# Moving a shared expert's down projection into the final pass of a transformer layer on 8 cores

**Trace summary.** How to read it: one execution, slowest core, us unless ns; L and a number is a source line. 1 busy time by engine, 2 the same in 40 slices (tenths; PEclk the granted TensorE clock), 3 DMA queues, 4 the chain that set the end, 5 groups by cost and what they waited for, 6 DMA issues and landing times.

```text
span 2096.1 us, 26841 instructions; the slowest of 8 cores (2040.1 to 2096.1 us)
## 1 busy us (share of the span) xinstructions
PE 1594.3 (76%) x11613; PEld 946.7 (45%) x11668; DVE 687.1 (33%) x937; ACT 568.1 (27%) x768; POOL 348.6 (17%) x464
## 2 busy tenths in 40 slices
PE   4989959999985797866998877856877478874820
PEld 1434425555542343322447555535565365643610
DVE  2545636676762444000232010111111210211158
ACT  1213348888880111000001202112112212122110
POOL 2200010000000003100101212253123521244100
PEclk9999979999997898978999989856999589975965
DMA  9899979999999705999669998718995298935854
GB/s 145 137 172 109 103 111 112 115 114 113 115 114 215 111 33 91 100 125 117 109 112 178 202 215 187 201 41 158 213 188 188 32 187 216 217 97 84 206 203 180
DMA packets 71669, 296.86 MB, mean 142 GB/s; under 512 B 36464, under 2 KB 36848, under 8 KB 47536
## 3 DMA queue, kind: packets, MB, share of 16 engines
q0 software_dynamic: 60048, 263.56, 73.9%
q1 hardware_dynamic: 11504, 31.59, 4.5%
HBM read 578.29 MB, written 96.99 MB: 322 GB/s over the span
## 4 chain that ended last, share of the span: by engine, by line
PE 48%; DMA 25%; ACT 8%; DVE 6%; another core or an unknown queue 6%; issue 4%; POOL 3%; POOLq 0%; DVEq 0%; SPq 0%; ACTq 0%
PE pd L920 8%; ACT F L979 6%; DMA Ygt<-y1d,idxall 6%; DMA gu<-wgu 5%; PE pQ L694 5%; PE pG L891 5%; PE AOps L767 4%; PE pU L900 4%; PE pd L862 4%; PE pc L788 3%; PE Sps L738 3%; DMA wd<-wdn_b 3%; PE pG L820 3%; DMA xown<-xt 2%
## 5 line engine op out<-in xcount | busy, mean ns | idle before, releaser
L1410 DVE TENSOR_TENSOR hT<-gs,pU 128x512 bf16<-128x512 bf16 x121 | 83.2, 688 | 702.8 <-PE pU L900 515.9
L979 ACT ACTIVATE F<-Sps 128x1024 bf16<-128x1024 f32 x288 | 288.5, 1024 | 55.7 <-PE Sps L745 55.7
L1001 ACT ACTIVATE gs<-pG 128x512 bf16<-128x512 f32 x143 | 85.4, 597 | 799.3 <-PE pG L891 492.2
L920 PE MATMUL pd<-wd,hT 128*128 128x0 bf16 x1936 | 225.4, 262 | 72.5 <-DMA wd<-wdn,spidx 37.8
L891 PE MATMUL pG<-ygT,gu 128*128 128x0 bf16 x1936 | 216.4, 261 | 80.0 <-issue 42.0
L900 PE MATMUL pU<-ygT,gu 128*128 128x0 bf16 x1936 | 203.1, 250 | 29.4 <-issue 29.4
L891 PEld LDWEIGHTS pG<-ygT,gu 128*128 128x128 bf16 x1936 | 166.6, 106 | 95.3 <-DMA gu<-wgu 33.3
L920 PEld LDWEIGHTS pd<-wd,hT 128*128 128x128 bf16 x1936 | 116.3, 100 | 183.2 <-DMA wd<-wdn,spidx 38.3
L767 PE MATMUL AOps<-F,VA 128*128 128x512 bf16 (+3 forms) x768 | 174.8, 330 | 18.3 <-ACT F L979 3.7
L900 PEld LDWEIGHTS pU<-ygT,gu 128*128 128x128 bf16 x1936 | 163.4, 103 | 55.9 <-issue 34.1
L738 PE MATMUL Sps<-QTA,KTA 70*128 70x512 bf16 (+3 forms) x768 | 174.4, 329 | 12.3 <-DMA QTA<-qx_b 12.3
(11 more groups left out here) (188 smaller groups left out, 1593.6 us busy)
## 6 DMA issues: line engine op xcount, KB each, us to landing
gu<-wgu POOLq DMA_DIRECT2D x85, 1024.0 KB
wdn_b<-wdn POOLq DMA_DIRECT2D x32, 1408.0 KB, 50.9
wd<-wdn_b POOLq DMA_DIRECT2D x32, 1408.0 KB
wgu_b<-wgu POOLq DMA_DIRECT2D x14, 1024.0 KB, 51.2
gu<-wgu_b POOLq DMA_DIRECT2D x14, 1024.0 KB
wqT<-wqt POOLq DMA_DIRECT2D x8, 1024.0 KB, 50.0
woT<-wot POOLq DMA_DIRECT2D x16, 512.0 KB, 19.4
ACC<-xo SPq DMA_DIRECT2D x8, 1024.0 KB, 34.4
```

The lines of the kernel that those rows point to most:

```text
L920: i = e.matmul(pd[m % 3][:].shape_from_register(shapes[1 + a]), hT[fc][:, 128 * a:128 * (a + 1)], wd[d % 2][:, 512 * fc:512 * (fc + 1)] .s ...
L979: e.activation(F[G % 4][:], Sps[G % 2][:], AF.Exp).then_inc(s_ae, 1)
L1001: e.activation(gs[v % 2][:], pG[v % 2][:], AF.Silu).then_inc(s_es, 1)
```

**Starting point.**

| what | us |
|---|---|
| three runs | 2102.45, 2197.95, 2218.47 (median 2197.95) |
| the profiled execution, its own time | 2097.97 |
| its span (slowest core, core 0) | 2096.1 |
| busy: TensorE / VectorE / ScalarE / GpSimd | 1594.3 / 687.1 / 568.1 / 348.6 |
| chain that ended last: TensorE, DMA | 48%, 25% of the span |

**Computes.**

```python
x = layernorm(x + attn(x))                       # 8192 tokens, D = 2048; the result is y1
top2 of softmax(y1 @ gate_w.T) over 8 experts    # weights renormalised to sum 1
h = silu(einsum('td,edf->etf', y1, w_gate)) * einsum('td,edf->etf', y1, w_up)   # F = 1408
routed = sum over the two chosen experts of gate * (h @ w_down)
shared = silu(y1 @ sw_gate) * (y1 @ sw_up) @ sw_down
y = layernorm(y1 + routed + shared)
```

**Change tried.** The shared expert's gate/up stays at position 0, and its `hTs` are kept. Its down projection moves behind the last instance and is done tile by tile: four column quarters of tile t go through three PSUM buffers, VectorE adds them to y1, then the routed rows, then the statistics; the last scaling is one ScalarE activation. y1 in f32 is stored to DRAM (`Y1F`) when it is normed and read back into four buffers `yk`. The four quarters of the shared down weights get buffers of their own: three are loaded in the spill instances, one in the last. The first instance's transposes move into the shared gate/up (after slices 8 and 10), with a third buffer for the transposed rows.

```diff
@@ pool_program
+        e.wait_ge(s_yp, 16 * NT)
         for pos in range(NP):
-            load_down(e, pos, 0)
-            load_down(e, pos, 1)
+            if pos >= 1:
+                load_down(e, pos, 0)
+                load_down(e, pos, 1)
...
+            else:
+                gather(e, 1, 2)
                 gather(e, 1, 3)
...
+                if fc == 10 and spilled(pos + 1):
+                    load_shared_down(e, ORDER[pos] - NE)
+                if fc == 6 and pos + 1 == NP - 1:
+                    load_shared_down(e, 3)
@@ sync_program
+            if t >= 1:
+                e.wait_ge(s_gd, t)
+                e.dma_start(Y1F[128 * (t - 1):128 * t, :], ACC[t - 1][:]
+                            ).then_inc(s_yp, 16)
...
+        e.wait_ge(s_eu, v_done(NF * NP - 1))
+        e.wait_ge(s_yp, 16 * NT)
+        for t in range(4):
+            e.dma_start(yk[t][:], Y1F[128 * t:128 * (t + 1), :]
+                        ).then_inc(s_yk[t], 16)
@@ pe_program
+        e.wait_ge(s_yp, 16 * NT)
         for fc in range(1, NF):
             shared_gate_up(fc)
-
-        e.wait_ge(s_eh, 2 * NF)
-        e.wait_ge(s_rd, R_POS)
-        for q in range(4):
-            e.wait_ge(s_wd[q % 2], 16 * (q // 2 + 1))
-            for t in range(NT):
...
-                for fc in range(NF):
-                    i = e.matmul(pd[m % 3][:],
-                                 hTs[fc][:, 128 * t:128 * (t + 1)],
-                                 wd[q % 2][:, 512 * fc:512 * (fc + 1)],
-                                 start=(fc == 0), stop=(fc == NF - 1))
-                i.then_inc(s_ed, 1)
-                if t % 4 == 3:
-                    gathered_transposed(1, m // 4)
+            if fc in (8, 10):
+                for h in range(4):
+                    gathered_transposed(1, h + (4 if fc == 10 else 0))
...
+        for t in range(NT):
+            for q in range(4):
+                if t == 0:
+                    e.wait_ge(s_sd[q], 16)
+                m = MR + 4 * t + q
+                if m - 3 < MR:
+                    e.wait_ge(s_ee, m - 2)
+                else:
+                    e.wait_ge(s_sa, m - 2 - MR)
+                for fc in range(NF):
+                    i = e.matmul(pd[m % 3][:],
+                                 hTs[fc][:, 128 * t:128 * (t + 1)],
+                                 sd[q][:, 512 * fc:512 * (fc + 1)],
+                                 start=(fc == 0), stop=(fc == NF - 1))
+                i.then_inc(s_ed, 1)
@@ act_program
-            e.wait_ge(s_fd, 8 * t + 7)
-            e.activation(small[:, 24:25], aggr[:, 1:2], AF.Sqrt,
+            p = t % 2
+            e.wait_ge(s_fd, 9 * t + 7)
+            e.activation(small[:, 24 + p:25 + p], aggr[:, 1:2], AF.Sqrt,
                          bias=epsc[:, 1:2]).then_inc(s_fa, 1)
+            e.wait_ge(s_fd, 9 * t + 9)
+            e.activation(yk[t % 4][:], yk[t % 4][:], AF.Identity,
+                         bias=small[:, 28 + p:29 + p],
+                         scale=small[:, 26 + p:27 + p]).then_inc(s_fy, 1)
@@ dve_program
-        e.wait_ge(s_sa, 32)
         for t in range(NT):
-            e.wait_ge(s_rl[t % 3], 16 * (t // 3 + 1))
-            if t >= 1:
-                e.wait_ge(s_fy, t)
+            acc = yk[t % 4]
+            e.wait_ge(s_yk[t % 4], 16 * (t // 4 + 1))
+            for q in range(4):
+                n = 4 * t + q
+                e.wait_ge(s_ed, MR + n + 1)
+                part = acc[:, 512 * q:512 * (q + 1)]
+                e.tensor_tensor(part, part, pd[(MR + n) % 3][:], ALU.add
+                                ).then_inc(s_sa, 1)
...
-            e.tensor_scalar(ACC[t][:], ACC[t][:], aggr[:, 0:1],
-                            small[:, 25:26], ALU.subtract, ALU.mult
-                            ).then_inc(s_fy, 1)
+            e.tensor_scalar(small[:, 28 + p:29 + p], aggr[:, 0:1],
+                            small[:, 26 + p:27 + p], -1.0, ALU.mult,
+                            ALU.mult).then_inc(fd.up(), 1)
```

More of the change, by code:

```diff
@@ L46 @@
 RT_COLS = ((0, 64), (64, 128), (128, 136), (136, 160), (160, 184), (184, 298))
-R_MKB, R_DL, R_POS, R_PKI, R_SPI, R_CNT = 21, 22, 37, 53, 73, 80
+R_MKB, R_DL, R_POS, R_PKI, R_SPI, R_CNT = 21, 22, 37, 53, 73, 83
 class Tick:
@@ L101, in build_nc @@
     PK = dtmp("pk", [2 * TC, D])
+    Y1F = nc.dram_tensor("y1_kept", [TC, D], F32, kind="Internal").ap()
     IDF = din("identf", [128, 128])
@@ L188, in build_nc @@
     assert off <= 9344
-    ygT = [sb(f"ygT{i}", RA + 16384 * ((i + 1) % 2), [128, ND * CAP], BF16)
-           for i in range(2)]
+    ygT = [sb(f"ygT{i}", (10240, 26624, 43008)[i], [128, ND * CAP], BF16)
+           for i in range(3)]
     hTs = [sb(f"hTs{i}", 67584 + 2048 * i, [128, TC], BF16)
            for i in range(NF)]
-    hT = [sb(f"hT{i}", 67584 + 1024 * i, [128, CAP], BF16)
+    hT = [sb(f"hT{i}", 100352 + 1024 * i, [128, CAP], BF16)
           for i in range(NF)]
@@ L202, in build_nc @@
           for i in range(2)]
-    Dsb = [sb(f"Dsb{i}", (201728, 205824, 78848, 82944)[i], [128, D], BF16)
+    sd = [sb(f"sd{i}", (111616, 122880, 134144, 43008)[i], [128, NF * 512],
+             BF16) for i in range(4)]
+    Dsb = [sb(f"Dsb{i}", (201728, 205824, 59392, 63488)[i], [128, D], BF16)
            for i in range(4)]
-    rload = [sb(f"rload{i}", RD + 8192 * i, [128, 2 * D], BF16)
-             for i in range(3)]
+    yk = [sb(f"yk{i}", RD + 8192 * i, [128, D], F32) for i in range(4)]
+    rload = [sb(f"rload{i}", 10240 + 8192 * i, [128, 2 * D], BF16)
+             for i in range(4)]
     pst = ExitStack()
@@ L321, in build_nc @@
     s_wd = [sem(f"down_ld{i}") for i in range(2)]
+    s_sd = [sem(f"shared_down_ld{i}") for i in range(4)]
+    s_yk = [sem(f"y1_back{i}") for i in range(4)]
+    s_yp = sem("y1_parked")
     s_gt = [sem(f"gathered{i}") for i in range(2)]
@@ L332, in build_nc @@
     s_sc = [sem(f"pk_stored{i}") for i in range(4)]
-    s_rl = [sem(f"pk_ld{i}") for i in range(3)]
+    s_rl = [sem(f"pk_ld{i}") for i in range(4)]
     s_fd = sem("final_dve")
@@ L336, in build_nc @@
     s_fy = sem("y_ready")
-    s_out = sem("y_stored")
+    s_out = [sem(f"y_stored{i}") for i in range(4)]
     KTv = KTA[:].rearrange("p (k s) -> p k s", s=TEXT)
@@ L348, in build_nc @@
     NP = NI + 1
+    MR = 16 * NI
     def v_of(pos, fc):
@@ L357, in m_of, with y_of @@
     def m_of(pos, q, a):
-        return 8 * q + a if pos == 0 else 32 + 16 * (pos - 1) + 4 * q + a
+        return 16 * (pos - 1) + 4 * q + a
     def m_done(d):
-        return 8 * (d + 1) if d < 4 else 32 + 4 * (d - 3)
+        return 4 * (d + 1)
+    def y_of(pos):
+        return 2 if pos == 1 else pos % 2
     def spilled(pos):
@@ L372, in wd_need @@
     def wd_need(d):
-        return sum(64 if spilled(i // 4) else 16
+        return sum(64 if spilled(i // 4 + 1) else 16
                    for i in range(d % 2, d + 1, 2))
@@ L455, in load_down @@
     def load_down(e, pos, q):
-        d = 4 * pos + q
+        d = 4 * (pos - 1) + q
         b = d % 2
@@ L459, in load_down @@
             e.wait_ge(s_ed, m_done(d - 2))
-        inst = ORDER[pos - 1] if pos else NE
-        if pos and inst >= NE:
+        inst = ORDER[pos - 1]
+        if inst >= NE:
             c = 6 * NF + 4 * ((inst - NE) * 4 + q)
@@ L468, in load_down @@
                 ).then_inc(s_wd[b], 16)
-        elif pos:
+        else:
             n = 4 * inst + q
@@ L472, in load_down, with load_shared_down @@
             e.dma_start(wd[b][:], WDN_B[inst, q]).then_inc(s_wd[b], 16)
-        else:
-            r = 128 * (4 * NE + q)
-            e.dma_start(wd[b][:], WDN[r:r + 128, :]).then_inc(s_wd[b], 16)
+    def load_shared_down(e, q):
+        if q == 3:
+            e.wait_ge(s_eu, v_of(2, 0))
+        r = 128 * (4 * NE + q)
+        e.dma_start(sd[q][:], WDN[r:r + 128, :]).then_inc(s_sd[q], 16)
     def gather(e, pos, a):
@@ L487, in scatter @@
     def scatter(e, pos, a):
-        e.wait_ge(s_ee, m_of(pos, 3, a) - 31)
+        e.wait_ge(s_ee, m_of(pos, 3, a) + 1)
         c = col(pos) + a
@@ L562, in pool_program @@
         gather(e, 1, 1)
+        e.wait_ge(s_yp, 16 * NT)
         for pos in range(NP):
-            load_down(e, pos, 0)
-            load_down(e, pos, 1)
+            if pos >= 1:
+                load_down(e, pos, 0)
+                load_down(e, pos, 1)
             if pos + 1 < NP:
                 load_gu(e, pos + 1, 0)
-            if pos == 0:
-                gather(e, 1, 2)
-            load_down(e, pos, 2)
+            if pos >= 1:
+                load_down(e, pos, 2)
             if pos + 1 < NP:
                 load_gu(e, pos + 1, 1)
-            if pos == 0:
+            if pos >= 1:
+                load_down(e, pos, 3)
+            else:
+                gather(e, 1, 2)
                 gather(e, 1, 3)
-            load_down(e, pos, 3)
             for fc in range(2, NF if pos + 1 < NP else 0):
@@ L615, in sync_program @@
                         ).then_inc(s_y1d, 16)
+            if t >= 1:
```

(74 more changed lines are left out.)

**Predicted.** Around the change the limit was TensorE in the shared down and mostly weight transfers in the expert stages. 65 us saved less 17 at the end gave 48 off 2097.97: 2050 us, from 2015 to 2108.

**Effect.** Faster: a run takes 0.68% less time than it did.

The changed kernel took 2085.99 us (median of four runs, 2084.11 to 2087.82). Its ratio to the kernel before is 0.9932, interval 0.9908 to 0.9956: about 14 us of 2098 less, where 48 had been forecast.

A forecast was written before the change was run, and what follows sets the result against it.

The forecast's parts named there:

- 65 saved in the middle: Moving the 79 us shared down block out lets the first expert's weights stream on; 65 us saved after 14 us of costs.
- 17 given back at the end: Final pass: eight tiles at 1.65 us more, 13 us, plus about 4 us for first product and last ScalarE scaling.
- the outcome held likeliest: Whole kernel: faster by over 2%, chance 0.55, against 0.34 for within 2% and 0.11 for slower.
- TensorE needs about 9.9 us for its 44 matmuls and stays hidden behind: Final pass, per tile: TensorE's 44 matmuls take about 9.9 us, hidden behind VectorE's about 11.2 us.
- the small operation: Final pass, VectorE per tile: added with four 0.69 us additions, less the 1.35 us scaling; 9.55 becomes about 11.2 us.
- The rival time, 2113 us: Final pass: PSUM stops drop TensorE to 1.2 GHz, about 19 us a tile, end costs some 80; slower had chance 0.11.
- 14 us off the middle for the gathers and the four late weight loads together: Middle: some 14 us for gathers now awaited by the first expert and for the four late loads.
- the parked y1: Middle: parking y1 should hide in the output projection; no cost was given.
- The spill instances as a free place: Spill stages, transfer share 0.13: the block's 46 us of transfer work, much of it shared down weights, partly moves there.

**Why the prediction was right in its direction and wrong in its size.**

Forecast was 48 us less, 65 saved in the middle and 17 given back at the end. Measured is 14 less. The time, 2085.99 us, lies in the forecast range (2015 to 2108), but in its upper half, and the outcome held likeliest, over 2% faster, did not come about. The main cause of the outcome: the middle gave 50 to 61 us, and the end took 46 to 50 of them back: 20 in the final pass, where three PSUM buffers stopped TensorE in every tile (109.9 us; with seven 90.0), about 16 for loads that fell into the last instance, and 9 for VectorE's added work. By the means of the cores the last instance (the last expert, up to the first addition of routed rows) starts 50 us earlier (1903.9 to 1853.8; core 0, the slowest: 61), then takes 16.5 us longer (84.8 to 101.3; core 0: 18.4), and the final pass 29.3 longer (80.6 to 109.9; core 0: 31.1). With both of these losses reduced, by seven PSUM buffers instead of three in the final pass and one quarter of the weights loaded in a spill instance, the kernel took 2066.49 us, a ratio of 0.9785 to the kernel before instead of 0.9932. On core 0, whose span fell by 11.4 us, the 37 us that are missing from the 48 divide into 14 in the final pass (31.1 instead of 17) and 23 in all that stands ahead of it (60.9 less 18.4 instead of 65).

**The step that failed most: "TensorE needs about 9.9 us for its 44 matmuls and stays hidden behind" VectorE's 11.2 us.** The sum of each engine's work was about right, the order was not: a tile cost 13.84 us on core 0. With three PSUM buffers for the four column quarters of a tile, TensorE can't do the fourth quarter until VectorE has made the tile's first addition, and VectorE comes to that only after the whole statistics of the tile before. TensorE stands idle some 3 us, is then mostly granted a clock of 0.60 instead of 1.00, and then needs 4.18 us for a quarter that takes about 2.4 at full clock, while VectorE has only two additions (1.4 us) to fill it. With seven buffers and nothing else changed the clock stayed at 1.00, a tile took 10.74 us and the final pass 90.0 on every core: 20 of the 29 us were the buffers, a cost that the forecast had put at nothing. The trace of the changed kernel parts the wait from the clock: in 8 of 56 tiles, seven on each core, the clock stayed at 1.00 behind the same idle, and there a tile took 12.28 us. So the wait alone cost about 1.5 us a tile, and the lowered clock, in the others, up to 1.7 more. The other 9.4 are VectorE's own work, 1.2 us per tile (10.74 against 9.55), where the forecast had 17 for the whole pass, 1.65 per tile: four additions in a row took 2.5 us, not four times 0.69, and the small operation next to nothing. That this was priced too high hid a part of the other error.

The Trainium skill (TensorE: Matmul & The Clock Gate, section "A second HAM failure mode: psum-queue depth-cycling") describes such a case in another kernel: cycling through PSUM makes TensorE idle briefly between groups of matmuls, and the re-throttle and re-warm cost throughput. The trace agrees, with a clock of 0.60 to 0.66 in the fourth quarter of six tiles read on core 0 and 1.00 between; here the wait for a buffer itself cost about as much.

**The rival time, 2113 us, had the right mechanism and too large a size.** In it TensorE, stopping for its three PSUM buffers, falls to the 1.2 GHz level for all 44 matmuls of a tile, 19 us. The clock fell for about one quarter in four, and not in every tile; a tile took 13.84 us on core 0.

**The last instance: a term that was not in the sum.** The forecast took 14 us off the middle for the gathers and the four late weight loads together, and of the parked y1 it spoke of the store alone, put at nothing; reading it back had no term. The read (4.2 MB) and the fourth quarter of the weights (1.4 MB) fell into the last instance, where they kept the transfer share at about 1.00 for 75 us of core 0; before, it had been 0.99 for 44 us and 0.46 for the rest. With that quarter loaded in the third spill instance the last instance shrank from 101.3 to 91.0; with only the first of four y1 tiles fetched ahead as well, to 85.9, against 84.8 in the kernel before. Holding back all four tiles until the last down weights had landed gained nothing (100.7), since the last scatter then waited out their transfer (9.36 us on core 7, where the changed kernel had 2.11). The Trainium skill (DMA: Bandwidth & Descriptors, section "Issuing engines are not separate DMA queues") states that transfers interleave on the same 16 engines, whichever engine started them. This case agrees: the y1 read from SyncE's queue cost 5.4 us (91.3 to 85.9) in a stage whose weights come from GpSimd's.

**The spill instances as a free place: right for one load, not for two.** One quarter in each changed the three by 2.3, 0.9 and -0.1 us (means of the cores), no more than kernels with the same code there differ by (2.4); the second in the third one made it 4.9 us longer (67.3 to 72.2), so that moving it gains about 5 net.

**The middle, 65 us: right mechanism, too large.** The block of 79 us was gone, yet the first instance started 54 us earlier (1099.1 to 1045.0). By the trace the gathers cost more than the 14 us that the forecast gave them and the late loads together: they need the table of indices, which lands 144 to 147 us after its issue, at 993.9 (997.5 before). Before, the shared down covered that; now TensorE waits 27.0 us for gathers, 21.1 of them behind slice 8 of the shared gate/up, and on core 0 that gate/up ends 16 us later (1035.5 instead of 1019.1). GpSimd waits for the table in both kernels, 64.1 and 65.2 us. This is read from the two traces and was not tried by a run; nor was whether the two slices left could have filled the wait, with all transposes behind slice 10. The store of y1, which was to hide in the output projection, did not: TensorE stood idle 20.6 us for it, its last landing coming at 831.9. As the table landed no later for it, TensorE would have come to the gathers' wait all the same.

**What to carry to other kernels.**

When matmuls are moved beside a serial chain on another engine, comparing the work of both engines per tile is not enough: count the PSUM buffers, and ask whether TensorE can finish the next tile while the other engine is still in this one. Here it couldn't, and paid for the wait and again for a lowered clock. And look at what a moved block was hiding, and which stage has to carry its loads in its new place: here the first instance lost its cover for a slow index table, and data parked in DRAM had to come back where the transfers were full.

**What was not expected of the hardware.**

On core 0 TensorE was idle for 2.5 to 3.2 us in each tile before the fourth quarter, and the granted clock was 0.60 to 0.66 in the 4.3 us that followed in the six tiles read, with 1.00 on either side; with seven buffers and nothing else changed it was 1.00 throughout the pass's matmuls, on every core. The same idle did not always lower it: on core 1 it stayed at 1.00 behind the first two idles of 2.6 us and fell behind the third. And a table of 44 KB, read while the weight casts kept the transfers at a share near 1.0 (0.95 to 1.04 from 860 to 980 on core 0), took 144 to 147 us to land, where 1 MB of y1 took 11.2 beside the last weights. The table went in over 5,600 packets of about 8 bytes; whether their number or the full transfers made it slow was not tried.
